# Moving x times D, the lead-in's PSUM banks, the send of the B and C rows, and ScalarE's tile copies in a fused scan and expert kernel

**Trace summary.** The page is one execution under the profiler, slowest core; times in us unless marked ns, Lnnn a source line. Parts: engine busy times, 40 slices in busy tenths (PEclk is TensorE's granted clock), DMA queues, the critical chain, the costliest instruction groups (busy, mean ns, idle before and its releaser), DMA issues.

```text
span 2071.5 us, 30721 instructions
## 1 busy us (share of the span) xinstructions
PE 1829.8 (88%) x8944; PEld 1215.3 (59%) x8944; DVE 1874.0 (90%) x2600; ACT 1482.9 (72%) x2946; POOL 1864.6 (90%) x1004
## 2 busy tenths in 40 slices
PE   3797998989899898998989999898998989989895
PEld 2564655656566565655656566565665656556563
DVE  4886999998999989999898999989999899999997
ACT  3765768686787867768677686866778687686664
POOL 2977999999999999999999899998998999999996
PEclk8899999989999899999999999999998999999997
DMA  8769889798998979889898998979989898998995
GB/s 308 269 222 361 269 312 357 272 372 257 355 317 289 374 247 370 282 313 353 264 379 258 332 337 278 370 244 368 301 301 357 262 383 264 341 337 264 385 304 144
DMA packets 279351, 640.78 MB, mean 309 GB/s; under 512 B 22272, under 2 KB 22784, under 8 KB 268944
## 3 DMA queue, kind: packets, MB, share of 16 engines
q1 hardware_dynamic: 185776, 446.36, 60.8%
q10 hardware_dynamic: 68832, 125.34, 16.5%
q0 software_dynamic: 24576, 67.13, 11.3%
HBM read 516.58 MB, written 122.16 MB: 308 GB/s over the span
## 4 chain that ended last, share of the span: by engine, by line
PE 40%; ACT 16%; DMA 13%; issue 11%; DVE 11%; POOL 7%; SPq 2%; ACTq 0%; DVEq 0%; POOLq 0%
PE z_ps L1221 20%; DMA xn<-in_x 6%; PE y_ps L1237 5%; ACT scan_ps L769 4%; POOL dbx L548 4%; PE proj_ps L1171 4%; DVE scan_ps L1065 3%; DMA bc_rows<-bc_row 3%; DMA b_sb<-bc_rows 3%; PE y_ps L1255 3%; DVE p_sb L1075 2%; PE xt_ps L1206 2%; DVE h_sb L1065 2%; ACT r_sb L790 1%; PE z_ps L1223 1%
## 5 line engine op out<-in xcount | busy, mean ns | idle before, releaser
L548 POOL TENSOR_TENSOR dbx<-b_sb,u_sb 128x1024 f32<-128x1024 f32 x512 | 1240.4, 2566 | 74.7 <-issue 43.4
L1065 DVE TENSOR_TENSOR_SCAN scan_ps<-scan_ps,dbx 128x512 f32<-128x512 f32 x704 | 855.0, 1220 | 105.8 <-ACT scan_ps L769 100.3
L1221 PE MATMUL z_ps<-w_sb,xsT 128*128 128x512 f32 x1920 | 902.1, 614 | 34.7 <-issue 17.1
L769 ACT ACTIVATE scan_ps<-delta,a_sb 128x512 f32<-128x512 f32 x1024 | 699.7, 686 | 282.1 <-DVE p_sb L1075 262.1
L1221 PEld LDWEIGHTS z_ps<-w_sb,xsT 128*128 128x128 f32 x1920 | 359.8, 198 | 412.0 <-issue 410.4
L1237 PE MATMUL y_ps<-ident,p_sb 128*128 128x128 f32 x2816 | 416.5, 283 | 108.9 <-DVE p_sb L1075 108.4
L1075 DVE TENSOR_TENSOR p_sb<-scan_ps,c_sb 128x512 f32<-128x512 f32 x704 | 472.6, 671 | 6.3 <-issue 3.5
L559 POOL TENSOR_TENSOR pp_sb<-h_sb,c_sb 128x1024 f32<-128x1024 f32 (+1 forms) x192 | 418.1, 2178 | 57.4 <-PE y_ps L1255 34.7
L1237 PEld LDWEIGHTS y_ps<-ident,p_sb 128*128 128x128 f32 x2816 | 334.2, 145 | 228.4 <-DVE p_sb L1075 135.1
L1065 DVE TENSOR_TENSOR_SCAN h_sb<-scan_ps,dbx 128x512 f32<-128x512 f32 x320 | 388.0, 1212 | 16.6 <-ACT scan_ps L769 11.4
L790 ACT ACTIVATE r_sb<-z_ps 128x512 f32<-128x512 f32 x240 | 141.7, 590 | 70.2 <-PE z_ps L1223 69.6
(11 more groups left out here) (134 smaller groups left out, 1456.0 us busy)
## 6 DMA issues: line engine op xcount, KB each, us to landing
w_sb<-in_ew SPq DMA_DIRECT2D x240, 1024.0 KB, 7.6
b_sb<-bc_rows SPq DMA_DIRECT2D x64, 1024.0 KB, 11.9
ys_rows<-r_sb ACTq DMA_DIRECT2D x240, 256.0 KB, 6.3
xs<-xs_rows ACTq DMA_DIRECT2D x238, 256.0 KB
c_sb<-bc_rows SPq DMA_DIRECT2D x64, 512.0 KB, 14.1
c_sb<-bc_rows SPq DMA_DIRECT2D x16, 1024.0 KB, 15.0
xo<-in_x SPq DMA_DIRECT2D x64, 256.0 KB, 9.5
out<-acc SPq DMA_DIRECT2D x64, 256.0 KB, 8.4
```

The costliest lines, as they stand in the source:

```text
L548: nc.gpsimd.tensor_tensor(dbx[:, k % DBX_PAIRS], b_sb[:, 2 * m:2 * m + 2, :], u_sb[:, dt % 2, :].unsqueeze(1).to_broadcast([P, 2, T]), ALU ...
L769: nc.scalar.activation(scan_ps[:, bank_of(j), :], delta[:, dt % 2, :], ACT.Exp, scale=a_sb[:, dt, n:n + 1]).then_inc(da_ready, 1)
L1065: nc.vector.tensor_tensor_scan(state, bank, dbx[:, j // 2 % DBX_PAIRS, r % 2, :], 0.0, ALU.mult, ALU.add).then_inc(scanned, 1)
L1221: nc.tensor.matmul(z_ps[:], xsT[:, slot, c, :], w_sb[:, i % WRING, c, :], start=(c == 0), stop=False)
```

**Timings so far.**

| what | value |
|---|---|
| median of 3 runs | 2082.07 us |
| the profiled execution's own time | 2073.28 us |
| its span | 2071.5 us |
| busy share: VectorE, GpSimd, TensorE, ScalarE | 90%, 90%, 88%, 72% |
| VectorE busy in 160 to 290 us (batch 0 goes over to batch 1) | 106.46 of 130 us |
| VectorE busy in 420 to 550 us (steady batches) | 121.28 of 130 us |
| x times D on TensorE (L1246) | 512 matmuls, median 275 ns |
| B and C rows of batch 1 sent (L382) | issued at 158.71 us |
| first B rows of batch 1 asked for (L387) | issued at 168.16 us |

**Reference program.**

```
xn = layernorm(x)
x_dbl = xn @ x_proj_w.T                      # 128 for delta, 16 for B, 16 for C
delta = softplus(x_dbl[..., :128] @ dt_proj_w.T + dt_proj_b)
state[d, n] = exp(delta * A[d, n]) * state[d, n] + delta * B[n] * xn[d]    # over 512 tokens
s = sum over n of state[d, n] * C[n]  +  xn * D
g = silu(mean of the top 2 experts' relu(xn @ expert_w[e] + expert_b[e]))
out = x + s * g
```

**Modification.** Four things. `XD_ADD_AT` gets one state per block: x times D of the blocks 0 and 3 stays at state 1 (units 1 and 49), that of blocks 1 and 2 goes from units 17 and 33 to units 29 and 42. In the lead-in, steps NT0 to NT3 and NX1 write banks of their own (`xt_ps`, `z_ps`, the halves of `y_ps`), and do not wait for the copy of the step before. In batch 0, SyncE's send of the B and C rows, the loads of them for batch 1 and the load of x for batch 2 stand two tiles earlier in its order. In ScalarE's units, `keep_turned` and the issue of `load_rows` for the tile after next come after the unit's exponential, where they stood ahead of it.

```diff
-XD_ADD_AT = 1
+XD_ADD_AT = (1, 13, 10, 1)
-SEND_AT = (11, 11)
+SEND_AT = 11
...
+        def step_bank(lead, name):
+            if not lead:
+                return proj_ps
+            return {"NT0": xt_ps[:].rearrange("p c q -> p (c q)"), "NT1": z_ps,
+                    "NT2": y_ps[:, 0].rearrange("p t q -> p (t q)"), "NT3": y_ps[:, 1].rearrange("p t q -> p (t q)"),
+                    "NX1": z_ps}.get(name, proj_ps)
...
-                        if i == SEND_AT[b > 0]:
+                        k = i + (2 if b == 0 else 0)
+                        if k == SEND_AT:
                             send_bc(b + 1)
-                        if i == 11:
+                        if k == 11:
                             sp.wait_ge(bc_out, (b + 2) * 16)
                             next_b(b, 0)
...
                 for j in range(UNITS):
-                    if j - LOAD_LAG in tiles and tiles[j - LOAD_LAG] + 2 < TILES:
-                        load_rows(b, par, tiles[j - LOAD_LAG] + 2)
...
-                    if j - EVAC_LAG in tiles:
-                        keep_turned(b, par, tiles[j - EVAC_LAG])
-                    if j - EVAC_LAG in tiles_over(b):
-                        keep_turned(0, 0, tiles_over(b)[j - EVAC_LAG])
...
                     da_unit(b, j)
+                    if j - EVAC_LAG in tiles:
+                        keep_turned(b, par, tiles[j - EVAC_LAG])
+                    if j - EVAC_LAG in tiles_over(b):
+                        keep_turned(0, 0, tiles_over(b)[j - EVAC_LAG])
+                    if j - LOAD_LAG in tiles and tiles[j - LOAD_LAG] + 2 < TILES:
+                        load_rows(b, par, tiles[j - LOAD_LAG] + 2)
...
-            def turn_x(b, dt, no):
-                bank_free(no)
+            def turn_x(b, dt, no, to):
+                if to is proj_ps:
+                    bank_free(no)
...
-            def x_proj_gate(par, half, no):
-                bank_free(no)
+            def x_proj_gate(par, half, no, to):
+                bank_free(no if to is proj_ps else no - half)
...
-                if n == XD_ADD_AT:
+                if n == XD_ADD_AT[dt]:
                     pe.wait_ge(proj_used, next_step(b, f"NT{dt}") + 1)
```

More of the change, by code:

```diff
@@ L479, in _ @@
                     if nxt:
-                        if i == SEND_AT[b > 0]:
+                        k = i + (2 if b == 0 else 0)
+                        if k == SEND_AT:
                             send_bc(b + 1)
-                        if i == 11:
+                        if k == 11:
                             sp.wait_ge(bc_out, (b + 2) * 16)
                             next_b(b, 0)
-                        if i == 12:
+                        if k == 12:
                             next_b(b, 1)
                             next_c(b, 0)
-                        if i == 13:
+                        if k == 13:
                             next_c(b, 1)
@@ L493, in _ @@
                             next_b(b, 2)
-                        if i == 14:
+                        if k == 14:
                             next_c(b, 2)
@@ L697, in ln_apply, with copy_t @@
                                      bias=shift[:, tt:tt + 1]).then_inc(xn_ready, 1)
-            def copy_t(b, par, dt, no):
+            def copy_t(b, par, dt, no, lead=False):
                 act.wait_ge(proj_done, no + 1)
@@ L703, in copy_t, with copy_tok @@
                     act.wait_ge(xd_used, from_start((b - 1) * DT))
-                nc.scalar.activation(xT[:, par, dt, :], proj_ps[:], ACT.Copy).then_inc(proj_used, 1)
-            def copy_tok(b, pair, no):
+                nc.scalar.activation(xT[:, par, dt, :], step_bank(lead, f"NT{dt}")[:], ACT.Copy).then_inc(proj_used, 1)
+            def copy_tok(b, pair, no, lead=False):
                 act.wait_ge(proj_done, no + 1)
@@ L709, in copy_tok @@
                 nc.scalar.activation(tok[:, 2 * pair:2 * pair + 2, :],
-                                     proj_ps[:, 0:2 * PROJ].rearrange("p (t r) -> p t r", r=PROJ),
+                                     step_bank(lead, f"NX{pair}")[:, 0:2 * PROJ].rearrange("p (t r) -> p t r", r=PROJ),
                                      ACT.Copy).then_inc(proj_used, 1)
@@ L833, in _ @@
             for dt in range(DT):
-                copy_t(0, 0, dt, step_no(None, f"NT{dt}"))
+                copy_t(0, 0, dt, step_no(None, f"NT{dt}"), True)
             for pair in range(2):
-                copy_tok(0, pair, step_no(None, f"NX{pair}"))
+                copy_tok(0, pair, step_no(None, f"NX{pair}"), True)
             copy_dun(step_no(None, "NR"))
@@ L1162, in turn_x @@
                 for tt in range(TT):
-                    last = nc.tensor.matmul(proj_ps[:, tt * P:(tt + 1) * P], xn[:, tt, dt * P:(dt + 1) * P],
+                    last = nc.tensor.matmul(to[:, tt * P:(tt + 1) * P], xn[:, tt, dt * P:(dt + 1) * P],
                                             ident[:], start=True, stop=True, is_transpose=True)
                 last.then_inc(proj_done, 1)
-            def x_proj_gate(par, half, no):
-                bank_free(no)
+            def x_proj_gate(par, half, no, to):
+                bank_free(no if to is proj_ps else no - half)
                 for tt in (2 * half, 2 * half + 1):
                     for c in range(DT):
-                        last = nc.tensor.matmul(proj_ps[:, (tt % 2) * PROJ:(tt % 2 + 1) * PROJ],
+                        last = nc.tensor.matmul(to[:, (tt % 2) * PROJ:(tt % 2 + 1) * PROJ],
                                                 xT[:, par, c, tt * P:(tt + 1) * P], xwg_sb[:, c, :],
                                                 start=(c == 0), stop=(c == DT - 1), skip_group_check=True)
-                    last = nc.tensor.matmul(proj_ps[:, (tt % 2) * PROJ + R + 2 * N:(tt % 2 + 1) * PROJ],
+                    last = nc.tensor.matmul(to[:, (tt % 2) * PROJ + R + 2 * N:(tt % 2 + 1) * PROJ],
                                             ones[0:1, 0:1].to_broadcast([1, P]), gb_sb[0:1, :],
@@ L1259, in add_y_quad, with steps_for @@
                 last.then_inc(pp_used, 1)
-            def steps_for(name, b, par, no):
+            def steps_for(name, b, par, no, lead=False):
                 if name[:2] == "NT":
-                    turn_x(b, int(name[2]), no)
+                    turn_x(b, int(name[2]), no, step_bank(lead, name))
                 elif name[:2] == "NX":
-                    x_proj_gate(par, int(name[2]), no)
+                    x_proj_gate(par, int(name[2]), no, step_bank(lead, name))
                 elif name == "NR":
@@ L1278, in _ @@
                     pe.wait_ge(w_const, 9 * 16)
-                steps_for(name, 0, 0, step_no(None, name))
+                steps_for(name, 0, 0, step_no(None, name), True)
             def batch(b, par, pair):
```

**Predicted.** VectorE was taken to set the pace, busy 121.28 of 130 us in a steady batch, with GpSimd close. Gains of 25 + 8 + 2.5, about 35 us, were cut to 31, giving 2051 us, range 2030 to 2073.

**Outcome.** Faster: a run takes 0.8% less time than it did.

The changed kernel takes 2062.43 us (median of four runs, 2061.97 to 2065.62) against 2080.89 us for the kernel before (2073.28 to 2083.14): a ratio of 0.992, 95% interval 0.9897 to 0.9944. A fourth run of the kernel before, 2079.71 us, is in its median now. The profiled execution of before is the fastest of its runs, so the two spans, 2071.5 and 2060.2 us, lie closer together (11.3 us) than the medians (18.5 us).

The account below looks back on a forecast made before the run.

Parts of the forecast that it names:

- the term of 25 us for the steady batches: Steady batches: ScalarE's later order and moved x times D together save 1.8 us a batch over 14 batches, about 25 us.
- waits of ScalarE, once behind the exponential: Steady batches: about a third of ScalarE's 3.3 and 1.6 us waits for turned rows comes off, 1.5 us a batch.
- moving x times D: Steady batches: 1.1 us leaves unit 17, turning steps of units 18 to 23 come sooner; net 0.3 us a batch.
- The change from batch 0 to batch 1: VectorE loses 14.8 us there as rows and x come late; a send some 10 us sooner gains 8 us.
- The lead-in: Before the first scan: three waits of 0.69 us for the copy and one at NX1 go, about 2.5 us.
- The rival that I named: Most tiles: later copy delays TensorE 0.7 us, a tenth reaching VectorE; row loads add as much; 2095 us; chance of slower 0.05.

**Why the prediction was right in its range and wrong in where the gain comes from.**

The measured 2062.43 us lies in the forecast range, and the direction is right. The forecast was 31 us of gain, 18.5 were measured, and its largest term failed. That the time still fell into the range is in part luck: without the term of 25 us for the steady batches the sum had only 8 + 2.5 = 10.5 us, and the lead-in and the change from batch 0 to batch 1 gave more than that.

The main cause of the measured gain is in two places that run once: the lead-in, where TensorE's turns of x no longer wait for ScalarE's copies out of one bank, and the change from batch 0 to batch 1, where the rows of B and C are sent sooner. With the lead-in's banks alone the kernel took 2068.71 us and with the earlier send alone 2067.48, both against 2078.14 for the kernel before, ratios of 0.996 (0.9943 to 0.9977) and 0.9946 (0.9929 to 0.9962). The two sum to 0.94%; the whole change brings 0.8%. The profiled executions of before and after differ by 5.7 us up to the first scan and by 6.8 us in the first two batches, of 11.3 us in all. The repeated batches, from which I had expected most, bring nothing: 124.86 us before and 125.03 after (means of batches 2 to 14), and two more executions with the repeated batches of before took 124.81 and 124.89 us. The medians lie 7 us further apart than the two profiled executions. A slow lead-in may be part of that, as one execution with the old lead-in reached its first scan at 51.61 us and not 46.18; no trace of a slower run of before shows it.

**The steady batches: 25 us expected, none found.** Two steps failed.

The first was that waits of ScalarE, once behind the exponential, would give a third of their time, 1.5 us a batch. With x times D where it was before and only ScalarE's order changed, a steady batch went from 124.86 to 124.59 us. From 250 to 1900 us ScalarE's waits for turned rows fell from 45.3 + 23.1 us to 2.2, as the prediction had it. But its wait for the tile's product, which still stands ahead of the exponential, rose from 52.0 to 86.9 us, and its wait for VectorE to be done with a scan bank from 212.8 to 251.6 us. So about half of the time went to the next thing that TensorE owes ScalarE and the rest to waiting for VectorE, and VectorE's own wait for the exponential stayed, 80.7 us before and 85.4 after. That ScalarE stood at these waits was read rightly; that a third of them was VectorE's time was a guess, and 0.27 us a batch came of it by the means, 0.5 by the medians of the times between scans. Taking the copy of the tile's product, and its wait, behind the exponential too is no way out. With it there the kernel took 2109.57 us, as TensorE then waited 47.1 us for `z_ps` to be emptied, where it had waited 4.6. The Trainium skill, page "Perfetto Trace Analysis", section "Tensor Engine Instruction (MATMUL, LD_WEIGHTS)", says that ScalarE's execution queue is strictly first in, first out. The traces agree: with the row load ahead of the exponential, a wait of 24.8 us over the span for the turned rows showed up at L737, an instruction that does not use them, and with the load behind the exponential that wait is 0.

The second was that moving x times D brings 0.3 us a batch, because its 1.1 us leaves a crowded place and "is given back" at units 29 and 42 at less cost. At unit 29 it stands ahead of the expert tile whose product ScalarE awaits before the exponential of unit 37, and the time from VectorE's scan of unit 36 to that of unit 37 (the gap behind unit 36) grows from 2.06 to 2.95 us. The 1.1 us itself was misread: four matmuls of 275 ns were counted, where the trace has eight records of that length for a block, overlapping, which hold TensorE for 0.9 us (in one block from 859.50 to 860.39 us). With block 1 alone put back at unit 17 the kernel took 2050.86 us against 2062.43, a steady batch 124.23 us against 125.03, and the gap was 2.05 us: this one position costs some 10 us (0.8 us a batch over 13 batches, 10.4 us). No gain at unit 17 stands against it: no gap from unit 17 to 35 differs by over 0.15 us between the two kernels. Block 2's move from unit 33 to 42 wins 0.89 us behind unit 39 and pays 0.88 us behind unit 56, nothing net by the medians. Yet of the two kernels that differ in it alone, the one without the move took 2059.69 us and the one with it 2050.86, and no run of either lies among those of the other. They were measured at different times (against 2078.14 and 2076.10 us for the kernel before). Their steady means, 124.59 and 124.23 us, from one profiled execution each, differ by waits of up to 1.8 us behind units 1 and 63 in single batches: waits there of over 0.25 us above the median sum to 5.8 us in the first and 1.0 in the second, and to 4.1 in the kernel before. Whether block 2's move shortens them stays open.

**The change from batch 0 to batch 1: 8 us expected.** The mechanism was right: the waits of 10.5 us for x and 5.4 us for B are gone, while GpSimd's for C grew from 1.1 to 5.8 us. The send was to leave some 10 us sooner; it left 17.8 us sooner, of which 5.7 are the lead-in's. Alone the earlier send takes 10.0 us off the first two batches (264.0 to 254.0). In the changed kernel they take 257.2; with block 1's x times D back they take 254.6, so most of the 3.2 us given away is x times D at unit 29 again.

**The lead-in: 2.5 us expected.** The four waits, three of 0.69 us and one of 0.54, were counted rightly, but they were not all. The first scan came 5.7 us sooner, and 5.4 us with the banks alone. What the term left out is TensorE's speed in this stretch: the first eight matmuls of 128x168 took 2.58 us before and 1.38 us after. That the waits had held it down is likely and not shown: with the banks of their own, in two of six executions these eight still took 2.58 us, and the first scan came at 42.90 and 44.12 us.

**The rival that I named** (TensorE waiting for a later copy to `xsT`) did not reach the end: with only ScalarE's order changed from before in the steady batches, TensorE's wait for ScalarE's copy ahead of the turns rose from 20.8 to 38.2 us over the span, but a steady batch was no longer than before, 124.59 us. Its time of 2095 us did not follow from its terms either: 0.7 us at 15 tiles of which a tenth counts, taken twice, is 2.1 us a batch and about 29 us in 14 batches, which put on 2082 us gives 2111, less the 10.5 us of the other two terms about 2101.

**What to carry to other kernels.**

When an engine works in order, a wait moved later may only hand its time on to the next wait of that engine. Here 66.2 us of ScalarE's waits for turned rows went, and 34.9 us came back at its next wait for TensorE and 38.8 us at its wait for VectorE. What the move is worth is read at the engine that sets the pace, here at VectorE's wait for the exponential, which did not fall. Before work is moved into a gap, look at what the engine does right behind that place and who waits for it: 0.9 us of TensorE's time at unit 17 showed in no gap, and at unit 29 it showed in full behind unit 36. And a trace cut at a mark that each iteration has, here the starts of the scans, tells one-time gains from repeated ones, which the kernel's time and busy shares do not.

**What was not expected of the hardware.**

The lead-in's length varies from execution to execution with the rate of TensorE's matmuls. In the profiled executions with the old single bank the first scan started at 46.18 and 51.61 us; in the six with the banks of their own at 40.45, 40.79, 41.62, 41.75, 42.90 and 44.12 us. In the last two of these the first eight matmuls of the projection still took 2.58 us, in the other four 1.38. The granted clock stands at 1.00 of full speed in the window of before from 23 to 26 us, which the durations contradict; the trace's first record of the clock begins only at 37.7 us, so this 1.00 is not a measured one:

```profile
23.00:26.00 3.00, 2.93 (x10) 2.60 (x10) 0.00 (x0) 0.00 (x0) 0.00 (x0) 1.00 1.05 408
```

The same form of matmul took 2.58 us per eight in this window and 1.41 us later in the same lead-in (28.70 us), a ratio of 1.83, close to that of TensorE's two levels, 1.2 and 2.4 GHz. In between, TensorE went from short groups with waits between them to longer ones. The Trainium skill, page "TensorE: Matmul & The Clock Gate", section "What's actually happening", says that the throttled level is the default and that activity releases it. By that rule pauses in the lead-in would cost twice, and the executions of before and after fit it: the faster level comes sooner where the waits are gone. When it comes is not the waits' doing alone: in the execution that reached its first scan at 51.61 us, TensorE had a single wait, of 0.54 us, from 22.77 to 35.06 us and stayed at 2.6 us per eight throughout. No run here held the pauses and changed only the clock, so the share of the two in the 5.4 us is an estimate: the waits that went are 3 x 0.69 + 0.54 = 2.6 us, and the other 2.8 us is what is left.
